# Evictions moved from ScalarE to VectorE in the projection stage, and another interleave ratio in the last sequence

**Trace summary.** One profiled execution on the slowest core, in us unless ns is written; L12 is line 12 of the kernel. 1 busy time (PEld: TensorE's weight loads), 2 busy tenths in 40 slices (PEclk: granted clock), 3 DMA queues, 4 the chain that ended last, 5 costly groups with the idle time before them and its releaser, 6 DMA issues.

```text
span 2382.5 us, 22256 instructions; the slowest of 8 cores (2352.3 to 2382.5 us)
## 1 busy us (share of the span) xinstructions
PE 1444.8 (61%) x5879; PEld 461.2 (19%) x5984; DVE 768.4 (32%) x1500; ACT 1254.0 (53%) x2369; POOL 96.4 (4%) x184
## 2 busy tenths in 40 slices
PE   2466766666656665664357666675767566665645
PEld 0122221111212121221023222221212111111212
DVE  1711112441253125333852111126213612441371
ACT  0166557777787686200012666675776667767002
POOL 0000000000000000000000000000000000000000
PEclk9667777877878797986579777786879688878967
DMA  6011111323332341556034001131335134324523
GB/s 100 9 18 19 18 18 27 71 41 75 71 62 45 75 89 41 100 104 113 0 62 98 12 15 18 18 62 36 68 83 98 28 69 79 73 46 105 98 35 81
DMA packets 46905, 135.82 MB, mean 57 GB/s; under 512 B 5680, under 2 KB 5808, under 8 KB 46784
## 3 DMA queue, kind: packets, MB, share of 16 engines
q0 software_dynamic: 27456, 100.67, 25.7%
q1 hardware_dynamic: 19328, 33.72, 4.2%
HBM read 218.26 MB, written 16.78 MB: 99 GB/s over the span
## 4 chain that ended last, share of the span: by engine, by line
PE 43%; issue 19%; DVE 18%; DMA 10%; ACT 9%; DVEq 1%; ACTq 1%; POOL 0%; SPq 0%; POOLq 0%
PE sg L488 11%; PE pacc L396 10%; ACT e_scr L506 6%; PE pacc L840 6%; PE pacc L583 5%; PE pacc L801 5%; DMA xr_stage<-x_cm 4%; DMA wbuf<-wpk 3%; DMA qb<-x_cm 3%; PE pacc L852 2%; PE pacc L632 2%; DVE ar L768 2%; DVE ar L754 2%; DVE v_scr L603 1%; DVE opt L611 1%
## 5 line engine op out<-in xcount | busy, mean ns | idle before, releaser
L506 ACT ACTIVATE e_scr<-sg 128x1024 bf16<-128x1024 f32 x1024 | 1035.7, 1019 | 381.7 <-PE sg L488 381.2
L488 PE MATMUL sg<-kb,qb 64*128 64x512 bf16 x2048 | 401.3, 476 | 410.9 <-ACT e_scr L506 410.9
L396 PE MATMUL pacc<-ln,wbuf 128*128 128x512 bf16 x1002 | 234.9, 396 | 15.1 <-DVE qb L439 6.2
L840 PE MATMUL pacc<-ar,wbuf 128*128 128x512 bf16 x492 | 158.2, 475 | 117.3 <-ACT e_scr L506 75.6
L801 PE MATMUL pacc<-ar,wbuf 128*128 128x512 bf16 x496 | 151.4, 443 | 96.3 <-DVE ar L776 80.0
L488 PEld LDWEIGHTS sg<-kb,qb 64*128 64x128 bf16 x2048 | 70.4, 98 | 707.8 <-issue 707.8
L506 ACT ACTIVATION_READ_ACCUMULATOR e_scr<-sg 128x1 f32 x1024 | 204.7, 200 | 0.0
L159 POOL DMA_DIRECT2D wbuf<-wpk x176 | 93.2, 531 | 2267.3 <-PE sg L488 856.2
L583 PE MATMUL pacc<-ln,wbuf 128*128 128x512 bf16 x491 | 131.4, 412 | 45.0 <-DVE opt L611 39.8
L852 PE MATMUL pacc<-ar,wbuf 128*128 128x512 bf16 x504 | 138.6, 423 | 33.0 <-DMA wbuf<-wpk 32.2
L864 ACT ACTIVATE rt_scr<-pacc 128x512 f32<-128x512 f32 x64 | 38.3, 599 | 212.4 <-PE pacc L840 212.4
(11 more groups left out here) (78 smaller groups left out, 1081.2 us busy)
## 6 DMA issues: line engine op xcount, KB each, us to landing
wbuf<-wpk POOLq DMA_DIRECT2D x176, 512.0 KB, 5.6
xr_stage<-x_cm SPq DMA_DIRECT2D x64, 256.0 KB, 5.4
out_cm<-out_stage SPq DMA_DIRECT2D x64, 256.0 KB, 4.0
qb<-x_cm POOLq DMA_DIRECT2D x4, 2048.0 KB, 27.3
ident_sb<-ident_in SPq DMA_DIRECT2D x1, 64.0 KB, 3.4
ones_sb<-ones_in SPq DMA_DIRECT2D x1, 32.0 KB, 1.8
indic_sb<-indic_in SPq DMA_DIRECT2D x1, 32.0 KB, 5.5
bqkv_sb<-bqkv SPq DMA_DIRECT2D x1, 12.0 KB, 10.5
```

What stands on the lines that cost most here:

```text
L396: lambda e, gq=gq, dcl=dcl, cc=cc, tt=tt, half=half: e.matmul(PA(half), wtile(gq, dcl, cc), ln[:, cc * 2048 + tt * 512: cc * 2048 + (tt + ...
L488: lambda e, p=p, lc=lc, mh=mh, n=n, r0=r0, g=g: e.matmul(sgs[g][:, n * 512:(n + 1) * 512], qb[r0:r0 + 64, p * 2048 + lc * 128: p * 2048 + ...
L506: lambda e, ab=ab, col=col, g=g, zt=zt: e.activation(e_scr[:, ab * 1024:(ab + 1) * 1024], sgs[g][:, :], AF.Exp, scale=float(SCALE), accum_ ...
L840: lambda e, gqr=gqr, dcl=dcl, cc=cc, pfr=pfr: e.matmul(PA(pfr), wtile(gqr, dcl, cc), ar1[:, 12288 + cc * 512: 12288 + (cc + 1) * 512], sta ...
```

**Timings so far.**

| what | value |
|---|---|
| time, median of 2 runs | 2375.82 us (2374.41 to 2377.24) |
| the profiled execution's own time | 2384.01 us |
| its span on the slowest core (core 0) | 2382.5 us |
| spans of the 8 cores | 2352.3 to 2382.5 us |
| PE busy | 1444.8 us (61%) |
| ACT busy | 1254.0 us (53%) |
| DVE busy | 768.4 us (32%) |
| mean granted TensorE clock, core 0 | 0.787 of full speed |

**Task.**

```python
def _L0_attn_ref(x, w_in, b_in, w_out, b_out):
    ...
    q, k, v = jnp.split(x_proj, 3, axis=-1)
    att = jnp.einsum('blhd,bmhd->blmh', q, k) * scale
    att = jax.nn.softmax(att, axis=2)
    opt = jnp.einsum('blmh,blhd->blhd', att, v).reshape(b, l, d)
    return opt @ w_out.T + b_out
...
    xr = mu_r * x + (1.0 - mu_r) * x_prev
    xk = mu_k * x + (1.0 - mu_k) * x_prev
    r = jax.nn.sigmoid(jnp.einsum('btc,dc->btd', xr, W_r))
    k = jnp.einsum('btc,dc->btd', xk, W_k)
    k_act = jnp.square(jax.nn.relu(k))
    out = r * jnp.einsum('btc,dc->btd', k_act, W_v)
...
x = x + _L0_attn_ref(_layernorm(x, axis=-1), ...)
x = x + _L0_ffn_ref(_layernorm(x, axis=-1), ...)
```

**Change tried.** In the projection stage ScalarE evicts one of four groups instead of two; VectorE takes the group with j = 2 as well. The interleave ratio of the last sequence is 27 instead of 34, the value that the first sequence has had all along.

```diff
@@ -400,7 +400,7 @@
                         last_mm = mmn
-                        use_sc = j % 2 == 0
+                        use_sc = j == 0
                         dst = kb if is_k else qb
@@ -896,7 +896,6 @@
                 last_ar1_reader_t = w.cnt["t_mm"]
 
-            rat = 34 if s == NSEQ - 1 else 27
             for b in range(NBLK):
@@ -904,7 +903,7 @@
                     for c in ga:
                         a_cost += c
-                        while carry is not None and b_cost * 20 < max(0, a_cost - 8) * rat:
+                        while carry is not None and b_cost * 20 < max(0, a_cost - 8) * 27:
```

**Forecast.** The prediction took TensorE to pace the projection quarters (0 us there); in the last sequence -81.8 + 80.1 gave about -2 us, with the final 180 us unchanged. It forecast 2374 us, range 2352 to 2394 us.

**Effect.** Change in run time: -0.28%.

The changed kernel takes 2370.06 us (median of 42 runs) against 2379.07 us (median of 41 runs) for the kernel before. The ratio is 0.9972, with a 95% interval of 0.996 to 0.9985: a gain of about 6.7 us (0.28% of 2379), clear of the noise and far inside the 2% band. The medians are over all runs, the ratio only over those in which neither half of the chip (die) ran at a lowered clock, which is why the medians lie 9 us apart and the ratio says 6.7. The profiled execution of the kernel after took 2371.12 us; its cores span 2346.6 to 2369.4 us.

The account below looks back on a forecast made before the run.

Parts of the forecast that it names:

- Moving one eviction of four from ScalarE to VectorE: Projection quarters: TensorE sets the pace and both evicting engines idle before evictions, so the move was put at 0 us.
- the prediction's 22 us: Projection stage: ScalarE is spared 32 evictions of about 0.69 us, some 22 us, in a stretch where it waits anyway.
- What is left over, 80.1 us: Behind the last Exp: block 2's leftover matmuls, ahead of the last block's post work, add 80.1 us, as in sequence 0.
- What the score stretch gives, 81.8 us: Last sequence's score stretch: shrinks from 645.4 us to sequence 0's 563.6 us at ratio 27, a gain of 81.8 us.
- The way to a slower end: Leftover section after the last Exp: runs like the final one, 92.5 us instead of 81.0, giving about 2386 us.

**Why the prediction was right, and which term was off.**

The prediction was 2374 us, an expected change of about -2 us, nearly all at the ratio; the measured change is -6.7 us (ratio 0.9972, 0.996 to 0.9985).

**Main cause of the outcome.** The lower ratio takes post work out of the last score stretch and runs it alone behind the stretch, at nearly the same price. By the mean over the eight cores the stretch fell from 639.5 to 552.1 us (-87.4) and the rest grew from 176.4 to 256.0 us (+79.6). With the ratio alone changed the kernel took 0.9981 of the time before (0.9964 to 0.9998). Of the 7.8 us that are left, 4.3 are less idle time of TensorE and 3.5 less busy time, at a higher granted clock (0.841 against 0.825 in these two stretches).

**Moving one eviction of four from ScalarE to VectorE is worth 0 us: right, as far as the runs resolve it.** The projection stages last 287.3 and 271.0 us after the change, 287.9 and 270.8 before. VectorE still idles before nearly all of its evictions, waiting for TensorE. With the evictions alone changed the ratio was 0.9994 (0.9977 to 1.0012), and TensorE's idle time behind the projections changed by 0.3 us. ScalarE's evictions fell from 50.1 to 25.1 us; the prediction's 22 us left out the reads of K's sums. It was time that ScalarE would have idled.

**What is left over, 80.1 us: right.** On core 0 it took 80.9 us, the whole growth behind the stretch was 79.6 us in the mean. Sequence 0, which already ran at ratio 27, was a good model for it.

**What the score stretch gives, 81.8 us: the mis-sized term.** It measured 87.4 us. The prediction subtracted sequence 0's stretch, at ratio 27, from the last sequence's, at 34, in one trace. That it used one core was not the fault: the mean over the cores of the same trace gives 80.8 us. The fault is that at ratio 27 the last sequence's stretch came to 552.1 us (553.6 with the ratio alone changed), where sequence 0's had taken 558.7. TensorE's idle time is the same in both, 196.3 us in sequence 0 before and 196.4 in the last sequence after; its busy time is not, 362.5 us at a granted clock of 0.834 and 355.9 at 0.847. The same order of instructions thus measures 552 to 560 us in different sequences and traces, and this scatter is as large as the net effect. That the sign came out as predicted was partly luck.

**Why overlap cost more than solitude.** The prediction gave no reason for the extra price and so had none to trust. Each receptance matmul group waited for a PSUM half which VectorE freed only when the sigmoid was there, and the sigmoid stood behind Exps on ScalarE: 48.7 us of waits in the last score stretch at ratio 34, 29.1 us at 27, on core 0. Alone, the eight groups that came out wait only 9.9 us for the product ahead of them. When the half was freed by a VectorE copy before the sigmoid (early freeing), the kernel with ratio 34 took 0.978 of the time before (0.9757 to 0.9804) and with ratio 27 0.9795 (0.9776 to 0.9815): no preference for 27 is left that these runs can show.

The idle time of TensorE shows how much this wait explains. Without early freeing the moved work takes 34.3 us of it inside the stretch and 30.0 outside; with early freeing 30.8 and 30.6. So the queue is the shown cause of about 4 us of the extra price. The rest of the extra price is busy time, 53.1 us inside against 49.6 outside, and with early freeing 48.7 against 56.8. It follows the granted clock of these single executions: the work left over, run alone, had 0.85 in the kernel after and 0.80 with early freeing. The extra copies added no idle time there (30.0 and 30.6 us). In the timed runs the mean clock of the cores was 0.800 with the ratio alone changed against 0.795 before, so the higher clock at the lower ratio is not that of one trace alone; why it was higher, and how much of the timed gain it makes, stays open.

**The way to a slower end: seen on one core.** The prediction had feared that the leftover would run like the final block's, some 11 us longer. In the kernel after it took 91.0 us on core 7, which is the slowest core. Busy time of that stretch, kernel after, core 7, columns as in the tables of stretches (us, busy us of PE, PEld, DVE, ACT, POOL, granted clock, DMA share, GB/s):

```profile
2109.50:2200.50 91.00, 58.43 (x190) 20.40 (x190) 32.05 (x56) 15.03 (x26) 6.34 (x12) 0.75 0.40 78
```

The granted clock was 0.75 there against 0.84 on core 0, and TensorE's waits for weight DMAs were 11.5 us against 7.0. Of the 10 us between these two cores 6.8 are busy time of TensorE. It happened on one core of eight, so the mean held.

**What to carry to other kernels.**

Before trading overlapped against solitary work, price the moved piece both ways; where the piece brings its waits along wherever it stands (34.3 us of TensorE's idle time inside, 30.0 alone), the trade is near zero; it turns into a loss once the stretch can't get shorter for another reason (ratio 20: Exps and the hand-over of score tiles, ScalarE busy 414 of 477 us, 1.36% slower). A small preference for less overlap can be in part the symptom of a buffer held across another engine's queue: freeing it early was worth 2.2%, the ratio 0.28%. Split such prices into busy and idle time of the engine, as means over all cores: at one and the same order the length of a stretch scattered by 7.5 us with the granted clock, the idle time by 0.8 us.

**What the runs showed of the hardware that I had not expected.**

- The profile can name the wrong releaser. Waits of the receptance matmuls put down to an Exp on ScalarE (48.7 us, 17 times) ended 0.25 to 0.6 us after a VectorE multiply; the semaphore that TensorE waited for was VectorE's. The timeline around the waits showed it.
- The score stretch at ratio 20, where TensorE idles 176.7 us until Exps free score tiles, is the same on all cores (476.9 to 477.2 us, granted clock 0.87). At 27, where TensorE's own work counts for more, it is not (547.3 to 563.5 us for sequence 0 in the kernel before, clock 0.82 to 0.86).
- At the same order of instructions TensorE's idle time hardly changes: 196.1 to 196.8 us in sequence 0's score stretch, in five kernels (means of the cores). Its busy time goes from 355.8 us at a granted clock of 0.844 to 364.1 at 0.831, and with it the length of the stretch, from 552.5 to 560.0 us.
- TensorE's busy time on the slowest core hardly tells the kernels apart: 1444.8 us before (core 0, 5879 matmuls recorded), 1446.3 us after (core 7, 5984 recorded). The Trainium skill, Perfetto Trace Analysis, § Tensor Engine Instruction (MATMUL, LD_WEIGHTS), says that the profiler estimates a matmul's end rather than observes it. No run here tests that. The stretch lengths don't rest on it; TensorE's waits and the split into busy and idle time do, and the split is used above only between kernels whose traces record as many matmuls in these stretches to within 4 (means of the cores).
